# Cross-attention block on one core: the second half of the key slots is copied after batch 3's queries, and GpSimd waits for it at batch 8's keys

## The chip, the cores and the metric

The kernel runs on one core of a Trainium2 chip. Its time is the device time of one launch in microseconds (us). The engines of the core run side by side and meet at semaphores: TensorE (PE) multiplies matrices, VectorE (DVE) and ScalarE (ACT) work elementwise, GpSimd (POOL) works elementwise out of SBUF, SyncE (SP) here does nothing but issue DMA transfers. ScalarE issues some transfers too. All transfers run on the core's 16 DMA engines.

## The reference

One transformer block of 16 batches: 256 query rows and 64 context rows each, 128 channels, 16 heads of 8 channels.

```
xq, ctx = layer_norm(x), layer_norm(context)
q = xq @ q_w ;  k, v = split(ctx @ kv_w)
attn = softmax(where(mask, -max, q k^T / sqrt(8)))        # per batch and head, 256 x 64
x = x + (attn v) @ proj_w + proj_b
y = x + gelu(layer_norm(x) @ fc1_w + fc1_b) @ fc2_w + fc2_b
```

## The kernel before, in words

A head has only 8 channels, so a plain product would use 8 of PE's 128 rows. The kernel spreads queries and keys over "slots": the 128 partitions are four groups of R = 32 rows, the 16 heads are G = 4 groups of four heads. Slots 0 and 2 hold the high parts and 1 and 3 the low parts for keys; for queries the high part lies in slots 0 and 1, the low part in 2 and 3. A product over all four slots is then a product in full precision. The keys of all 16 batches are projected in two halves of 8 batches (512 columns each), split into a high part by ScalarE (semaphore `k_hi`) and a low part by VectorE (`k_split`), and copied from `khl` to `ks` by four DMAs of 256 KB a half: `key_slots(n)`, lines 262 to 270, each adding 16 to `ks_loaded[n]`.

Queries are made batch by batch: ScalarE normalises x (`xn`), PE transposes it (line 925), ScalarE copies it (`xt`), PE projects it, ScalarE rounds it to the high part (line 485, `qhi_done`) and VectorE forms the rest (line 729, `qlo_done`). `slots(b, turn)`, lines 272 to 283, waits for `qhi_done` and `qlo_done` and issues five DMAs of 128 KB: one into `qm[turn]` (queries for the maxima, 32 rows) and four into `qs[turn]`. A mask copy of 256 KB a batch goes into other rows of `qm`; SyncE issues those of batches 0 to 3, ScalarE the later ones (line 207, in the order of its own work).

For each batch PE forms rough scores from `km` (32 rows of keys) and `qm` to find each row's maximum (`scores_for_max`), VectorE takes the maxima (line 737), PE transposes them (line 951), and PE forms the final scores from `kbd` (all 128 rows) and `qs`, to which it adds mask and maximum through `qm`. ScalarE takes exponentials (line 552), PE weighs the values and sums, and so on. The order on each engine is written by hand in steps. Step i does the final scores of batch i, the scores for the maxima of batch i + 2, and the queries of batch i + 3. On PE step i is: two groups of final scores of batch i, the transposes of the maxima of i + 1, two groups of scores for the maxima of i + 2, then the rest in alternation with the transposes and the projection for batch i + 3. A wait holds up everything behind it on its engine. `scores_for_max` of batch b waits for `km_done`, for the bank that VectorE has read, and for `qm_loaded` of its turn, which counts the mask copy and the query copy.

GpSimd builds `km` for batch b + 1 and `kbd` for batch b in `prepare(b)` (lines 369 to 374), after PE's final scores of batch b - 1. So `prepare(3)` builds `km` for batch 4, and `prepare(7)` is the first that reads the second half of the keys, with `km` for batch 8.

SyncE's list is the order of all its copies: after the loads and the first key half come the slots of batches 0 and 1, two masks, the slots of batch 2, the second key half, the slots of batch 3, and then a loop over the slots of batches 4 to 15. After all batches an MLP over 8 chunks of rows ends the kernel.

Of the kernel before, what the change touches and what calls it, by code (L numbers as in the profile page):

```python
# [35 lines left out]
B, N, M, C = 16, 256, 64, 128  # L36
# [25 lines left out]
def ds(start, size):  # L62
    return bass.ds(start, size)


def xattn_block(nc, x, ctx_in, mask, mask_t, weights, vecs, rows, ident_in, hsel_in, vsel_in,
                rsel_in, ident_m_in, out):
    stack = ExitStack()
    with stack:
# [125 lines left out]
        def wait(eng, s, value):  # L195

            if not isinstance(value, int) or value > 0:
                eng.wait_ge(s, value)

        def value(eng, v):  # L200

            return v if isinstance(v, int) else eng.snap(v)

        def copy_mask(eng, b, turn):

            at, pair = M * (turn % 2), value(eng, (b - turn % 2) // 2)
            eng.dma_start(
                qm[turn][RM:P, :, :].bitcast(F32),
                maskt[at:at + M, ds(pair, 1), :].bitcast(F32).to_broadcast([M, G, N]))\
                .then_inc(qm_loaded[turn], 16)  # L210
# [33 lines left out]
        @block.sync  # L244
        def _(sp):

            for par in range(2):
                sp.sem_inc(yo_free[par], 16)
            xv = x.rearrange("b (t p) c -> p (b t) c", p=P)
            sp.dma_start(ident_m[RM:P, :], ident_m_in).then_inc(ld_i, 16)  # L250
            sp.dma_start(cs[:, :, :], ctx_in.rearrange("(u e) m c -> (e m) u c", e=2)).then_inc(ld_c, 16)
            sp.dma_start(xs[:, 0:XC[1], :], xv[:, 0:XC[1], :]).then_inc(ld_x[0], 16)
            sp.dma_start(vec[:, :], vecs).then_inc(ld_v, 16)
            sp.dma_start(ident[:, :], ident_in).then_inc(ld_v, 16)
            sp.dma_start(mkw[:, :, :], mask).then_inc(ld_k, 16)
            sp.dma_start(mktw[:, :], mask_t).then_inc(ld_t, 16)
            sp.dma_start(w[:, 0:W1], weights[:, 0:W1]).then_inc(ld_w, 16)
            sp.dma_start(xs[:, XC[1]:XC[2], :], xv[:, XC[1]:XC[2], :]).then_inc(ld_x[1], 16)
            sp.dma_start(w[:, W1:WCOLS], weights[:, W1:WCOLS]).then_inc(ld_f, 16)
            sp.dma_start(xs[:, XC[2]:XC[3], :], xv[:, XC[2]:XC[3], :]).then_inc(ld_x[2], 16)  # L260

            def key_slots(n):


                cols = slice(512 * n, 512 * n + 512)
                for part, done in enumerate((k_hi, k_split)):
                    sp.wait_ge(done, n + 1)
                    for s in (part, part + 2):
                        sp.dma_start(ks[R * s:R * s + R, :, cols].bitcast(F32), khl[:, part, cols].bitcast(F32))\
                          .then_inc(ks_loaded[n], 16)  # L270

            def slots(b, turn):


                for part, done in enumerate((qhi_done, qlo_done)):
                    sp.wait_ge(done, b + 1)
                    if part == 0:
                        sp.dma_start(qm[turn][0:R, :, :].bitcast(F32), qhl[turn % 2][:, 0, :].bitcast(F32))\
                          .then_inc(qm_loaded[turn], 16)
                    for s in range(2):  # L280
                        at = R * (2 * part + s)
                        sp.dma_start(qs[turn][at:at + R, :, :].bitcast(F32), qhl[turn % 2][:, part, :].bitcast(F32))\
                          .then_inc(qs_loaded[turn], 16)


            sp.wait_ge(zero_km, 2)

            def zero_place(turn):
                sp.dma_start(qm[turn][RX:RM, :, :].rearrange("p g n -> p (g n)").bitcast(F32),
                             km[0][RX:RM, :, :, :].rearrange("p g h m -> p (g h m)").bitcast(F32))\  # L290
                  .then_inc(qm_loaded[turn], 16)

            for b in range(2):
                zero_place(b)
            sp.wait_ge(mask_ready, 1)
            for b in range(2):
                copy_mask(sp, b, b)
            key_slots(0)
            for b in range(2, 4):
                zero_place(b)  # L300
            for b in range(2):
                slots(b, b)
            for b in range(2, 4):
                copy_mask(sp, b, b)
            slots(2, 2)
            key_slots(1)
            slots(3, 3)
            with sp.Fori(0, B // 4 - 1) as t:
                for e in range(4):
                    slots(4 * t + e + 4, e)  # L310

            ov = out.rearrange("b (t p) c -> p (b t) c", p=P)

            def store(j, par):
                first, ready = value(sp, CH * j), value(sp, j + 1)
                sp.wait_ge(y_done, ready)
                sp.dma_start(ov[:, ds(first, CH), :], yo[par][:, :, :]).then_inc(yo_free[par], 16)

            with sp.Fori(0, NCH // 2 - 1) as t:
                store(2 * t, 0)  # L320
                store(2 * t + 1, 1)
            store(NCH - 2, 0)

            for half in range(2):
                sp.wait_ge(y_done, NCH + half)
                t = CH // 2 * half
                sp.dma_start(ov[:, NT - CH + t:NT - CH + t + CH // 2, :], yo[1][:, t:t + CH // 2, :])\
                  .then_inc(yo_free[1], 16)

            sp.wait_ge(yo_free[0], 16 * (NCH // 2) + 16)  # L330
            sp.wait_ge(yo_free[1], 16 * (NCH // 2) + 32)
# [3 lines left out]
        def _(pool):  # L335
# [11 lines left out]
            def project_bias(b):  # L347

                nc.gpsimd.tensor_tensor(
                    x1[:, ds(TB * b, TB), :], xs[:, ds(TB * b, TB), :],  # L350
                    pb[:, :].unsqueeze(1).to_broadcast([P, TB, C]), ALU.add).then_inc(xb_done, 1)

            def k_for_max(b, par):

                nc.gpsimd.tensor_tensor(  # L355
                    km[par][0:R, :, :, :],
                    ks[0:R, :, ds(M * b, M)].bitcast(F32).unsqueeze(2).to_broadcast([R, G, HG, M]),
                    hsel[0:R, :].unsqueeze(1).unsqueeze(3).to_broadcast([R, G, HG, M]), ALU.mult)\
                    .then_inc(km_done, 1)

            def k_slots(b, par):

                nc.gpsimd.tensor_tensor(  # L363
                    kbd[par][:, :, :, :],
                    ks[:, :, ds(M * b, M)].bitcast(F32).unsqueeze(2).to_broadcast([P, G, HG, M]),
                    hsel[:, :].unsqueeze(1).unsqueeze(3).to_broadcast([P, G, HG, M]), ALU.mult)\
                    .then_inc(kbd_done, 1)

            def prepare(b, par):

                pool.wait_ge(t_mm, 4 * (b - 1))
                if not isinstance(b, int) or b + 1 < B:
                    k_for_max(b + 1, 1 - par)
                k_slots(b, par)

            def prepare_v(b, par):

                wait(pool, od_mm, b - 1)
                nc.gpsimd.tensor_tensor(
                    vbd[par][:, :, :, :],  # L380
                    vraw[:, ds(b, 1), :].rearrange("p o (q r) -> p (o q) r", q=G).unsqueeze(2)
                    .to_broadcast([P, G, 2, R]),
                    vsel[:, :, :].unsqueeze(1).to_broadcast([P, G, 2, R]), ALU.mult).then_inc(vbd_done, 1)
# [18 lines left out]
            prepare(2, 0)  # L402
            prepare_v(1, 1)
            project_bias(1)
            pool.wait_ge(ks_loaded[1], 64)
            with pool.Fori(0, (B - 4) // 2) as t:
                prepare(2 * t + 3, 1)
                prepare_v(2 * t + 2, 0)
                project_bias(2 * t + 2)
                prepare(2 * t + 4, 0)  # L410
                prepare_v(2 * t + 3, 1)
                project_bias(2 * t + 3)
            prepare(B - 1, 1)
            prepare_v(B - 2, 0)
            project_bias(B - 2)
# [806 lines left out]
```

## Time and profile before

| | us |
|---|---|
| median of 3 runs | 217.16 |
| lowest and highest | 215.64, 218.31 |
| the profiled execution | 215.99 |
| its span in the profile | 214.2 |
| PE busy | 176.4 |
| VectorE busy | 129.9 |
| ScalarE busy | 120.7 |
| GpSimd busy | 98.1 |
| attention loop on PE, about | 41 to 146 |

The profile's times count from the start of the span. "Issue" in the chain of waits is time in which an engine waited for nothing that the profile could name; a wait for a DMA can be hidden in it. DMA share is the mean busy share of the 16 DMA engines, and can read a little over 1 since packets overlap. PEclk is the clock granted to TensorE as a part of 2.4 GHz, so 0.50 is its 1.2 GHz level. A landing time counts from the start of a DMA's issue to its semaphore.

### The profile page before, as it was taken

Reading aid. Unit: us, or ns where it says so; the run is one execution under the profiler, and the core shown is the slowest. Engines: PE = TensorE matmul, PEld = TensorE weight load, DVE = VectorE, ACT = ScalarE, POOL = GpSimd, SP = SyncE. Lnnn points to the kernel's source line nnn. Section 1 sums busy time; section 2 is a strip of 40 time slices with the busy share of each in tenths; the row PEclk is TensorE's granted clock in tenths of the full one; section 3 lists DMA queues with packets and bytes.
Section 4 is the critical chain, followed back from the end, with each engine's and each line's share of the span. In section 5 each row is a group of like instructions: output and inputs, shape, how many; then the busy total and the mean of one; then the engine's idle time right before and its main releaser. Section 6 shows DMA issues by size and latency. Waiting matters only on the chain.

```text
span 214.2 us, 4526 instructions
## 1 busy us (share of the span) xinstructions
PE 176.4 (82%) x1500; PEld 146.6 (68%) x1500; DVE 129.9 (61%) x350; ACT 120.7 (56%) x245; POOL 98.1 (46%) x82
## 2 busy tenths in 40 slices
PE   0045819890699999999997898989989999999984
PEld 0033409890677778887776766866669889998884
DVE  4489836695356788677777766866768722432111
ACT  6135431773177778777776574673589753355400
POOL 5002039674098777789775785832004221022200
PEclk9999999998599999999999999999999999999999
DMA  4999998399847667875665752500000110111102
GB/s 115 233 338 233 226 213 183 94 141 125 133 121 158 132 145 140 171 166 135 125 131 132 171 122 63 117 0 0 5 0 0 52 50 8 41 49 52 49 21 77
DMA packets 26224, 23.93 MB, mean 112 GB/s; under 512 B 2320, under 2 KB 23952, under 8 KB 26208
## 3 DMA queue, kind: packets, MB, share of 16 engines
q1 hardware_dynamic: 22784, 20.28, 41.9%
q10 hardware_dynamic: 3264, 3.15, 8.0%
q0 software_dynamic: 160, 0.30, 0.9%
q8 instruction: 9, 0.15, 0.3%
q14 instruction: 7, 0.06, 0.1%
HBM read 4.32 MB, written 2.10 MB: 30 GB/s over the span
## 4 chain that ended last, share of the span: by engine, by line
PE 73%; DVE 8%; DMA 8%; issue 6%; ACT 3%; SPq 1%; POOL 1%; DVEq 0%; ACTq 0%; POOLq 0%
PE bank L892 68%; DMA ks<-khl 4%; DMA ident<-in_ident 4%; PE bank L925 2%; PE bank L951 2%; PE bank L1094 2%; DVE cn L697 1%; POOL km L355 1%; DVE stats L667 1%; DVE x L745 1%; ACT L602 1%; ACT pt L611 1%; DVE stats L762 0%; ACT xn L470 0%; DVE on L756 0%
## 5 line engine op out<-in xcount | busy, mean ns | idle before, releaser
L355 POOL TENSOR_TENSOR km<-ks,hsel 32x1024 fp32r<-32x1024 f32 x16 | 30.1, 1885 | 38.5 <-PE bank L892 25.9
L737 DVE TENSOR_REDUCE mc<-bank 128x8 f32<-128x512 f32 x64 | 40.8, 682 | 11.2 <-PE bank L892 11.2
L892 PE MATMUL bank<-km,qm 128*128 128x256 f32 x128 | 28.8, 335 | 14.7 <-issue 10.1
L552 ACT ACTIVATE pt<-bank 128x512 f32<-128x512 f32 x64 | 36.7, 597 | 5.9 <-PE bank L892 5.5
L892 PE MATMUL bank<-qs,kbd 128*128 128x256 f32 x128 | 34.7, 299 | 1.5 <-ACT vraw L532 0.6
L892 PE MATMUL bank<-qm,rsel 128*128 128x256 f32 x128 | 32.7, 283 | 0.0
L611 ACT ACTIVATE pt<-bank,b 128x512 f32<-128x512 f32 x32 | 21.8, 690 | 19.3 <-PE bank L892 19.2
L892 PEld LDWEIGHTS bank<-km,qm 128*128 128x128 f32 x128 | 20.4, 204 | 17.2 <-issue 16.2
L424 POOL TENSOR_TENSOR cs<-x,row 128x512 f32<-128x512 f32 x8 | 10.3, 1290 | 45.1 <-DVE cn L843 31.7
L892 PEld LDWEIGHTS bank<-w,pt 128*128 128x128 f32 x256 | 29.7, 192 | 1.6 <-issue 1.0
L892 PE MATMUL bank<-w,pt 128*128 128x128 f32 x256 | 29.9, 275 | 0.9 <-DVE cn L843 0.9
L363 POOL TENSOR_TENSOR kbd<-ks,hsel 128x1024 fp32r<-128x1024 f32 x16 | 30.2, 1886 | 1.0 <-PE bank L892 1.0
L892 PE MATMUL bank<-qs,w1hl 128*128 128x512 f32 x96 | 26.3, 409 | 0.8 <-DVE qs L835 0.8
L892 PEld LDWEIGHTS bank<-qs,kbd 128*128 128x128 f32 x128 | 24.6, 193 | 2.8 <-ACT vraw L532 0.8
L892 PEld LDWEIGHTS bank<-qm,rsel 128*128 128x128 f32 x128 | 24.6, 192 | 0.0
L892 PEld LDWEIGHTS bank<-qs,w1hl 128*128 128x128 f32 x96 | 16.8, 189 | 4.3 <-DVE qs L835 1.0
L745 DVE TENSOR_TENSOR x<-x,bank 128x256 f32 (+1 forms) x16 | 6.7, 421 | 17.7 <-PE bank L892 17.7
L892 PE MATMUL bank<-pt,vbd 128*32 128x256 f32 x256 | 17.1, 385 | 0.4 <-DVE on L756 0.4
L843 DVE TENSOR_TENSOR cn<-bank,cs 128x512 f32<-128x512 f32 x7 | 4.8, 692 | 20.5 <-PE bank L892 20.5
L892 PE MATMUL bank<-pt,vsel 128*32 128x256 f32 x256 | 16.8, 379 | 0.0
L470 ACT ACTIVATE xn<-xs,shift,rstd 128x128 f32<-128x128 f32 (+1 forms) x32 | 14.1, 494 | 3.4 <-DVE shift L662 2.7
L494 ACT ACTIVATE lnd<-bank 128x256 f32<-128x256 f32 x16 | 6.1, 384 | 16.4 <-PE bank L892 14.4
(92 smaller groups left out, 273.6 us busy)
## 6 DMA issues: line engine op xcount, KB each, us to landing
qs<-qhl SPq DMA_DIRECT2D x64, 128.0 KB, 3.9
qm<-maskt ACTq DMA_DIRECT2D x12, 256.0 KB, 3.9
ks<-khl SPq DMA_DIRECT2D x8, 256.0 KB, 6.9
qm<-qhl SPq DMA_DIRECT2D x16, 128.0 KB, 2.8
out<-cn SPq DMA_DIRECT2D x7, 256.0 KB, 2.3
xs<-in_x SPq DMA_DIRECT2D x2, 512.0 KB, 8.1
qm<-maskt SPq DMA_DIRECT2D x4, 256.0 KB, 6.3
cs<-in_ctx SPq DMA_DIRECT2D x1, 512.0 KB, 5.6
```

The costliest lines, as they stand in the source:

```text
L355: nc.gpsimd.tensor_tensor(km[par][0:R, :, :, :], ks[0:R, :, ds(M * b, M)].bitcast(F32).unsqueeze(2).to_broadcast([R, G, HG, M]), hsel[0:R, ...
L363: nc.gpsimd.tensor_tensor(kbd[par][:, :, :, :], ks[:, :, ds(M * b, M)].bitcast(F32).unsqueeze(2).to_broadcast([P, G, HG, M]), hsel[:, :].u ...
L424: nc.gpsimd.tensor_tensor(x1b[par][:, :, :], x1[:, ds(CH * j, CH), :], row[:, 1:2, :].to_broadcast([P, CH, C]), ALU.add).then_inc(x1b_done, 1)
L470: last = nc.scalar.activation(xn[par][:, t, :], xs[:, ds(TB * b + t, 1), :].squeeze(1), ACT.Identity, bias=shift[:, ds(NC + TB * b + t, 1) ...
L494: nc.scalar.activation(lnd[:, :], nd[:, N:2 * N], ACT.Ln).then_inc(ln_done, 1)
L552: nc.scalar.activation(pt[par][:, 2 * k:2 * k + 2, :], t_bank[k % 2][:, :].rearrange("p (j n) -> p j n", j=2), ACT.Exp, scale=SCALE).then_ ...
L611: nc.scalar.activation(gl[par][:, k, :], s_bank[k][:, :], ACT.Gelu, bias=b1[:, k:k + 1])\
L737: nc.vector.tensor_reduce(mc[par][:, t, RX + 8 * half:RX + 8 * half + 8], s_bank[k][:, :].rearrange("p (h m) -> p h m", m=M), AX.X, ALU.ma ...
L745: nc.vector.tensor_tensor(x1[:, ds(TB * b, TB), :], x1[:, ds(TB * b, TB), :], pj[:, 0:N].rearrange("p (t c) -> p t c", t=TB), ALU.subtract ...
L843: nc.vector.tensor_tensor(yo[par][:, :, :], t_bank[par][:, :].rearrange("p (t c) -> p t c", t=CH), x1b[par][:, :, :], ALU.add).then_inc(y_ ...
L892: return nc.tensor.matmul(o, lhsT, rhs, start=start, stop=stop, **kw)
L925: last = nc.tensor.transpose(misc[:, P * t:P * t + P], xn[par][:, t, :], ident[:, :])
```

## The change

In SyncE's list `slots(3, 3)` and `key_slots(1)` change places. On GpSimd the body of the loop becomes a function `two(first)`; it is written out for batches 2 to 5 ahead of the wait for `ks_loaded[1]`, and the loop behind the wait runs over the rest.

```diff
             slots(2, 2)
+            slots(3, 3)
             key_slots(1)
-            slots(3, 3)
             with sp.Fori(0, B // 4 - 1) as t:
...
             prepare(2, 0)
             prepare_v(1, 1)
             project_bias(1)
+
+            def two(first):
+                prepare(first + 1, 1)
+                prepare_v(first, 0)
+                project_bias(first)
+                prepare(first + 2, 0)
+                prepare_v(first + 1, 1)
+                project_bias(first + 1)
+
+            two(2)
+            two(4)
             pool.wait_ge(ks_loaded[1], 64)
-            with pool.Fori(0, (B - 4) // 2) as t:
-                prepare(2 * t + 3, 1)
-                prepare_v(2 * t + 2, 0)
-                project_bias(2 * t + 2)
-                prepare(2 * t + 4, 0)
-                prepare_v(2 * t + 3, 1)
-                project_bias(2 * t + 3)
+            with pool.Fori(0, (B - 8) // 2) as t:
+                two(2 * t + 6)
```

On SyncE, behind the slots of batch 2 (a minus is the order before, a plus the order now; L278 and L282 are a batch's slots, L269 the keys):

```order
+L278 DMA qm<-qhl 32x4x256 [waits qhi_done]
+L282 DMA qs<-qhl 32x4x256 x2
+L282 DMA qs<-qhl 32x4x256 [waits qlo_done]
+L282 DMA qs<-qhl 32x4x256
 L269 DMA ks<-khl 32x4x512 [waits k_hi]
 L269 DMA ks<-khl 32x4x512
 L269 DMA ks<-khl 32x4x512 [waits k_split]
 L269 DMA ks<-khl 32x4x512
-L278 DMA qm<-qhl 32x4x256 [waits qhi_done]
-L282 DMA qs<-qhl 32x4x256 x2
-L282 DMA qs<-qhl 32x4x256 [waits qlo_done]
-L282 DMA qs<-qhl 32x4x256
```

The five copies of batch 3 are now ahead of the four key copies, and behind the keys come the copies of batch 4, in the loop.

On GpSimd, from `prepare(2)` on, the order before (numbers are buffers, L355 builds `km`, L363 `kbd`):

```order
L355 TENSOR_TENSOR km1<-ks,hsel 32x1024 [waits t_mm]
L363 TENSOR_TENSOR kbd0<-ks,hsel 128x1024
L379 TENSOR_TENSOR vbd1<-vraw,vsel 128x256
L349 TENSOR_TENSOR x1<-xs,pb 128x256
L406 UNCONDITIONAL_BRANCH [waits ks_loaded1]
```

The same place now, up to the first of the four batches that are written out, and the last of them with the wait:

```order
L355 TENSOR_TENSOR km1<-ks,hsel 32x1024 [waits t_mm]
L363 TENSOR_TENSOR kbd0<-ks,hsel 128x1024
L379 TENSOR_TENSOR vbd1<-vraw,vsel 128x256
L349 TENSOR_TENSOR x1<-xs,pb 128x256
L355 TENSOR_TENSOR km0<-ks,hsel 32x1024 [waits t_mm]
L363 TENSOR_TENSOR kbd1<-ks,hsel 128x1024
L379 TENSOR_TENSOR vbd0<-vraw,vsel 128x256 [waits od_mm]
...
L379 TENSOR_TENSOR vbd1<-vraw,vsel 128x256 [waits od_mm]
L349 TENSOR_TENSOR x1<-xs,pb 128x256
L417 UNCONDITIONAL_BRANCH [waits ks_loaded1]
```

The wait for the second key half has moved from the entry of `prepare(3)` to that of `prepare(7)`, behind four more batches of work.

## Rows read from the trace of the kernel before

**Rows 1.** The page: busy us by engine, and the chain by engine.

```profile
span 214.2 us, 4526 instructions
PE 176.4 (82%) x1500; PEld 146.6 (68%) x1500; DVE 129.9 (61%) x350; ACT 120.7 (56%) x245; POOL 98.1 (46%) x82
PE 73%; DVE 8%; DMA 8%; issue 6%; ACT 3%; SPq 1%; POOL 1%; DVEq 0%; ACTq 0%; POOLq 0%
```

**Rows 2.** The chain in order of time: start us, us, what.

```profile
48.12 0.22 PE bank L951 x2
48.34 7.18 issue
55.52 2.05 PE bank L892 x8
```

**Rows 3.** Timeline of PE: start us, us, line, operation, count, [idle before <-releaser].

```profile
47.96 0.38 PE L951 MATMUL bank<-ident,mc 128*128 128x128 f32 x2
55.52 1.19 PE L892 MATMUL bank<-km,qm 128*128 128x256 f32 x4 [7.18 <-issue]
57.37 0.63 PE L925 MATMUL bank<-ident,xn 128*128 128x128 f32 x2
...
62.85 0.73 PE L892 MATMUL bank<-km,qm 128*128 128x256 f32 x4
...
69.14 0.73 PE L892 MATMUL bank<-km,qm 128*128 128x256 f32 x4
```

**Rows 4.** Timeline of POOL: the keys of batches 3 and 4.

```profile
45.65 1.89 POOL L355 TENSOR_TENSOR km<-ks,hsel 32x1024 fp32r<-32x1024 f32 x1 [1.44 <-PE bank L892]
59.25 1.88 POOL L355 TENSOR_TENSOR km<-ks,hsel 32x1024 fp32r<-32x1024 f32 x1 [8.49 <-PE bank L892]
```

**Rows 5.** Timeline of SyncE's issues: batch 2, keys, batch 3, batch 4.

```profile
39.83 2.54 SPq L282 DMA_DIRECT2D qs<-qhl  x4
42.41 2.55 SPq L269 DMA_DIRECT2D ks<-khl  x4
46.49 0.55 SPq L278 DMA_DIRECT2D qm<-qhl  x1
47.08 2.81 SPq L282 DMA_DIRECT2D qs<-qhl  x4
59.98 0.56 SPq L278 DMA_DIRECT2D qm<-qhl  x1
```

**Rows 6.** DMA issues in 46.4:50.2: count, KB each, median us to landing.

```profile
qm<-qhl SPq DMA_DIRECT2D x1, 128.0 KB, 8.9
```

**Rows 7.** The same view in 59.9:64.

```profile
qm<-qhl SPq DMA_DIRECT2D x1, 128.0 KB, 2.8
```

**Rows 8.** The tile ks in 42.4:45.

```profile
L269 SPq DMA_DIRECT2D ks<-khl x4: 601/604/611, 42.4 to 44.3; - x4
DMA to landing us min/median/max: 5.1/8.5/10.3
```

**Rows 9.** Stretches: us, busy (x) of PE, PEld, DVE, ACT, POOL, PEclk, DMA share, GB/s.

```profile
43.60:51.90 8.30, 4.74 (x39) 4.45 (x38) 7.68 (x18) 4.37 (x12) 5.72 (x5) 0.99 1.07 130
56.00:58.00 2.00, 2.00 (x11) 2.00 (x10) 1.29 (x2) 0.00 (x0) 0.00 (x0) 0.50 0.88 141
58.00:60.90 2.90, 2.90 (x34) 2.25 (x37) 1.61 (x3) 2.38 (x6) 1.65 (x1) 0.89 0.02 6
```

**Rows 10.** DMA in 43.9:51.9: all queues.

```profile
DMA packets 556, 1.03 MB, mean 129 GB/s; under 512 B 58, under 2 KB 64, under 8 KB 555
```

**Rows 11.** The page: queue, kind, packets, MB, share of 16 engines' span.

```profile
q8 instruction: 9, 0.15, 0.3%
```

**Rows 12.** DMA in 39.9:43.6: queue, packets, MB, share.

```profile
q1 hardware_dynamic: 675, 0.63, 70.6%
```

**Rows 13.** Timeline of ScalarE in 51:61 (ACTq issues the masks).

```profile
51.49 0.49 ACT L470 ACTIVATE xn<-xs,shift,rstd 128x128 f32<-128x128 f32 x1 [2.73 <-DVE shift L662]
51.50 0.73 ACTq L207 DMA_DIRECT2D qm<-maskt  x1
51.89 0.48 ACT L470 ACTIVATE xn<-xs,shift,rstd 128x128 f32<-128x128 f32 x1
52.39 0.60 ACT L552 ACTIVATE pt<-bank 128x512 f32<-128x512 f32 x1
58.03 0.38 ACT L477 ACTIVATE xt<-bank 128x256 f32<-128x256 f32 x1 [5.05 <-PE bank L925]
...
60.66 0.64 ACTq L207 DMA_DIRECT2D qm<-maskt  x1
```

**Rows 14.** DMA in 56:58.2: queue, packets, MB, share of 16 engines.

```profile
q10 hardware_dynamic: 264, 0.26, 71.4%
```

**Rows 15.** Stretches around the stall, columns as in rows 9.

```profile
55.50:58.60 3.10, 3.08 (x14) 3.10 (x15) 1.43 (x3) 0.56 (x2) 0.00 (x0) 0.50 0.77 123
48.30:51.80 3.50, 0.04 (x1) 0.00 (x0) 3.05 (x7) 0.69 (x2) 2.46 (x3) 1.00 1.06 123
51.80:55.50 3.70, 0.00 (x0) 0.01 (x1) 0.00 (x0) 1.17 (x3) 0.00 (x0) 0.50 1.10 152
```

**Rows 16.** DMA in 51.9:57.1: all queues.

```profile
DMA packets 887, 0.83 MB, mean 159 GB/s; under 512 B 91, under 2 KB 877, under 8 KB 887
```

**Rows 17.** DMA in 23.9:25.9: all queues.

```profile
DMA packets 231, 0.43 MB, mean 215 GB/s; under 512 B 24, under 2 KB 24, under 8 KB 231
```

**Rows 18.** DMA in 52.4:56: queue, packets, MB, share.

```profile
q1 hardware_dynamic: 623, 0.57, 111.7%
q10 hardware_dynamic: 1, 0.00, 0.2%
```

## The prediction, made before the changed kernel was run

> **What bounds the kernel now.** I read the page's shares first [rows 1]. TensorE (PE) is busy 82% of the span, no other engine over 61%, and PE carries 73% of the chain that ended last. I then read that chain in order of time [rows 2]. Around it stand short pieces of PE work; one piece is no work at all: 7.18 us of "issue" from 48.34 to 55.52, the longest piece in the attention loop. After it PE work follows PE work, one batch every 6.3 us. So a shift of the loop there goes through to the end of the kernel.
>
> PE's timeline [rows 3] says what stands behind the 7.18 us. The transposes of batch 2's maxima start at 47.96, and the next instruction is the score pass for the maxima of batch 3. It needs three things: its keys km, its queries qm, and a free bank. GpSimd began those keys at 45.65 and takes 1.89 us [rows 4], so they were ready at 47.5. The queries were issued by SyncE at 46.49 [rows 5] and landed 8.9 us later [rows 6], at 55.39, 0.13 us before PE moved. **The stall is the landing of one 128 KB copy.** The same copy for batch 4, issued at 59.98, landed in 2.8 us [rows 7], at 62.78, and PE read it at 62.85 with almost no slack.
>
> Why 8.9? Between 42.41 and 44.96 SyncE had issued the four key copies of the second half, 256 KB each [rows 5], which took 5.1 to 10.3 us to land [rows 8]. In 43.60:51.90 the DMA share is 1.07 at 130 GB/s, and it remains full until 58, then falls to 0.02 [rows 9]. In 43.9:51.9 nearly all packets are over 1 KB (556 packets, 1.03 MB, mean 129 GB/s) [rows 10]. These are the keys. Only from 51.9 does the queue come to batch 3.
>
> **The change part by part.** GpSimd's wait first. Before, it stood ahead of the keys of batch 4; those began at 59.25 after 8.49 us of idleness, released by PE [rows 4], not by the keys, which had landed by 54.6 (last issue about 44.3, at most 10.3 us [rows 5, 8]). The 8.49 us are the echo of PE's stall. Without the reordering this wait costs 0, and moving it gives 0. After the change the keys are issued at about 49.9 and, as worked out below, land by 62 or so; GpSimd asks for them at batch 8's keys, 4 batches of 6.3 us after batch 4's. Cover: over 15 us. The unrolled loop adds no arithmetic; its instructions are more program to fetch. All such fetches of the old kernel took 0.3% of the span [rows 11], 0.6 us, so I take 0, with 0.5 as the upper end.
>
> Now SyncE. It issues the same 16 + 64 + 8 slot copies; four are moved behind five.
>
> *Batch 3.* Its query copy is issued at the same 46.49, since it waits for ScalarE and not for the queue. What is in front of it now is only batch 2's slots. In 39.9:43.6 they moved 0.63 MB [rows 12], and with the keys gone the queue is then empty for about 3 us. The copy lands in 2.8 us, at 49.3. PE's stall shrinks from 7.18 to about 1.3 us. But PE soon meets other waits: ScalarE can prepare the queries of batch 4 only after VectorE's chain of scales ends at 51.4, its normalisation runs until 52.37 and its second exponential until 52.99 [rows 13]. Before, the transposes of batch 4 on PE began at 57.37, now at about 52.4: **5.0 us earlier**. PE would come to the scores of batch 4 at about 57.4 to 57.9 instead of 62.85 (5.5 us after those transposes before).
>
> *Batch 4.* Here the keys are now. SyncE is through with batch 3 at 49.89 [rows 5] and issues the keys directly. Batch 2's slots moved their last bytes 1.2 us after their issue ended (42.37, 43.6), so batch 3's do at 51.1. Then the keys take the engines for 8.3 us (43.60 to 51.90) [rows 9]. ScalarE's mask copy of batch 4 is issued at 51.50, as before [rows 13], in the midst of the keys; its 264 packets took 71.4% of 2.2 us, that is 1.6 us [rows 14]. So the engines are occupied until 51.1 + 8.3 + 1.6 = 61.0. The query copy of batch 4 will be issued early, at about 55 (52.99 plus the 1.95 us that lie between the copy at 58.03 and the issue at 59.98 [rows 13, 5]), but it stands behind all this. An idle queue gives a landing 1.8 us after its first bytes (issued 59.98, packets from 61.0 [rows 9], landed 62.78); a full one 3.5 us (first at 51.9, landed 55.39). So it lands at 62.8 to 64.5; I take 63.7, the middle, because its queue is full behind it but no longer holds four slot copies of one burst. PE starts it at about 63.7 instead of 62.85: **0.85 us later than before**. The stall has not gone, it has moved: some 6 us at batch 4.
>
> The same result from the other side: all these bytes must pass ahead of batch 4's scores in both kernels. Before, the engines worked without a gap from 42 to 57.8. Now they stand idle between 43.6 and 47.4 or so, and finish the same work 3 us later.
>
> *The clock.* In 48.30:51.80 PE did 0.04 us of work at 1.00; in 51.80:55.50 and, already working, in 55.50:58.60 the granted clock was 0.50 [rows 15], the 1.2 GHz level; afterwards 1.00. From batch 3's scores to batch 4's took 62.85 - 55.52 = 7.33 us, from there to batch 5's 69.14 - 62.85 = 6.29 [rows 3]. The slow start is worth 1.04 us. The new stall is about as long, so this price falls after 63.7 again, while the comparison point already holds it: **+1.04 us**.
>
> Sum for the likeliest: +0.85 + 1.04 = **+1.9 us**. Behind it the queue carries batch 4's slots and mask: 0.83 MB passed in 5.2 us [rows 16], until about 66.5, and batch 5's copy is issued at 63.7 + 4.5 (55.52 to 59.98) = 68.2. So the stall doesn't repeat. The profiled execution took 215.99 us, giving 217.9; it is 1.17 below the median of the three, 217.16. Against the median: **219.1**. Bounds from 62.8 and 64.5 alone: +1.0 and +2.7, so 218.2 to 219.9, and with fetching 220.4.
>
> **Rivals.**
>
> *B, the keys go faster.* The first half of the keys passed in 23.9:25.9 at 215 GB/s, with the same packet size [rows 17]. At that rate 1.05 MB take 4.9 us instead of 8.3, the engines are free at 57.6, the copy lands at 59.4 to 61.1, and batch 4 starts 1.75 to 3.45 us earlier; of the clock's 1.04 us some or none returns. That gives -0.7 to -3.4 us: 213.7 to 216.5. For it: other work on the chip is different by then. Against: in the second half, with the same predecessor (a batch's slots), the rate was 130 GB/s over 8 us while PE was at work and while it stood. 15%.
>
> *C, slower: the mask copies overtake.* ScalarE has its own queue (q10). If the two queues shared the engines packet by packet, the mask of batch 5, issued around 55.7 (0.68 us after batch 4's queries, as 60.66 after 59.98), would get its 1.6 us out of the 5 us before 61.0, ahead of the queries in SyncE's queue. Landing 64.4 to 66.1, with the clock +2.6 to +4.3 us: 219.8 to 221.5. It decides against the old kernel from the first microsecond, and is slower by 2% only at its upper end. Against it: the mask copy issued at 51.50 had 1 packet in 52.4:56, beside 623 of q1 [rows 18], and 264 in 56:58.2. Requests were served in order of issue, whichever engine sent them. 12%.
>
> The Trainium skill ("DMA: Bandwidth & Descriptors", on queues, rings and completion order) says that each DMA engine takes turns between queue rows, a packet at a time. This trace does not agree, with 1 packet beside 623; by that rule the sum would be rival C's.
>
> *D, it does what it appears to do: no late copy.* If the queries of batch 4 did not wait behind the keys, they would land 2.8 us after 55, at 57.8, when PE comes to them: 62.85 - 57.9 = 5.0 us, and the clock stays at 1.00. 212.2. For it speaks only that batch 4's landing in the old profile was 2.8; that queue was empty. 6%.
>
> **The numbers.** Likeliest case A (stall moved by one batch) 67%, B 15%, C 12%, D 6%. About 2% (4.3 us) is what a measurement of this kernel can tell from no change; the three runs alone span 2.7 us. Faster by over 2% is D: 0.06. Slower by over 2% (over 221.5) takes C's upper half and A's upper end with such a spread: 0.10. Within: 0.84. The range leaves out D and the upper tip of C and includes B: 214.0 to 221.3. Case A alone, with 0.3% for the spread of runs: 217.5 to 221.0.
>
> **What would show it.** In the profile of the changed kernel: PE's score pass of batch 3 at 49.3 to 50 (batch 3's copy lands in under 3.5 us); the transposes of batch 4 at 52.4; a new "issue" piece in the chain of about 6 us, ending at 62.8 to 64.5, with batch 4's qm copy taking some 8 to 9 us; 2 KB packets at 120 to 130 GB/s from 51 to 59.5; clock 0.50 until about 3 us after PE resumes; GpSimd never waiting for ks after batch 3. I am wrong if the keys pass in 5 us (B), if q10 packets appear among the keys before their turn for batch 5 (C), if batch 4's copy lands in 3 us (D), or if the first stall does not shrink because something other than the keys delayed it.

## The result and the profile after

| | before | changed |
|---|---|---|
| median of 20 runs each, us | 216.46 | 217.59 |
| ratio, 95% interval | 1 | 1.0062 (1.0035 to 1.0089) |
| difference, us | | +1.3 (+0.8 to +1.9) |

The changed kernel is slower by a little, under 2%. The ratios here and below leave out the executions that took over 1.5% more than the fastest of their kernel; the profiled executions of the changed kernel (220.33 us) and of the one without the keys (214.0 us) are such, so I read places and lengths from them, and not the sum. The attention loop of the changed kernel starts 0.71 us later than in the old profile (batch 3's queries are issued at 47.20 instead of 46.49). "In the old profile's time" below means with 0.71 us taken off.

The page, in the same form as [rows 1]:

```profile
span 218.5 us, 4502 instructions
PE 176.5 (81%) x1500; PEld 146.0 (67%) x1500; DVE 130.2 (60%) x350; ACT 120.9 (55%) x245; POOL 97.8 (45%) x82
PE 63%; DMA 13%; DVE 13%; ACT 4%; issue 3%; SPq 2%; POOL 1%; ACTq 0%; DVEq 0%; POOLq 0%
```

The work is the same to 0.1 us on PE. In the chain, DMA has gone from 8% to 13%, issue from 6% to 3%: the stall now has a name. The chain in order of time (start us, us, what), the answer to [rows 2]:

```profile
54.57 0.41 issue
55.04 0.39 ACT qhl L491
55.45 8.79 DMA qm<-qhl
64.36 2.07 PE bank L898 x8
```

The copy of batch 4's queries, issued at 55.45, took 8.79 us and PE waited for it. PE's timeline, the answer to [rows 3]:

```profile
50.11 0.71 PE L898 MATMUL bank<-km,qm 128*128 128x256 f32 x4 [1.06 <-issue]
53.24 0.41 PE L931 MATMUL bank<-ident,xn 128*128 128x128 f32 x2 [1.95 <-ACT xn L476]
58.02 0.38 PE L957 MATMUL bank<-ident,mc 128*128 128x128 f32 x2
64.36 1.22 PE L898 MATMUL bank<-km,qm 128*128 128x256 f32 x4 [5.95 <-DMA qm<-qhl]
72.55 0.74 PE L898 MATMUL bank<-km,qm 128*128 128x256 f32 x4
```

The stall of 7.18 us ahead of batch 3's scores has shrunk to 1.06 us. The transposes of batch 4 begin at 53.24, 52.53 in the old profile's time, where they were at 57.37. Then PE stands for 5.95 us ahead of batch 4's scores, which begin at 63.65 in the old profile's time instead of 62.85. Five microseconds were won and given back within one batch, with 0.8 us on top.

The stretches around it, columns as in [rows 9]:

```profile
44.90:48.20 3.30, 3.30 (x29) 3.25 (x28) 3.23 (x11) 2.55 (x7) 1.83 (x1) 1.00 0.03 5
51.60:60.20 8.60, 5.17 (x54) 3.76 (x54) 4.71 (x12) 6.32 (x14) 5.28 (x4) 1.00 1.07 127
61.80:64.30 2.50, 0.00 (x0) 0.00 (x0) 0.00 (x0) 0.00 (x0) 0.00 (x0) 0.50 1.11 191
64.30:68.60 4.30, 4.24 (x19) 4.16 (x19) 1.98 (x3) 1.29 (x3) 0.38 (x1) 0.50 0.66 113
68.60:72.50 3.90, 3.90 (x49) 2.81 (x48) 1.61 (x4) 2.52 (x7) 3.90 (x3) 1.00 0.45 102
```

First row: from 44.9 to 48.2 the DMA engines do nothing (share 0.03); in the old kernel the keys ran then. Second row: the keys, share 1.07 at 127 GB/s, beside busy engines. From 61.8 on the clock is at 0.50, and it comes back at 68.6, 4.2 us after PE began again. GpSimd's keys for batch 4 are released by PE, and not by a copy:

```profile
54.59 1.89 POOL L355 TENSOR_TENSOR km<-ks,hsel 32x1024 fp32r<-32x1024 f32 x1 [3.11 <-PE bank L898]
```

### The profile page after: what moved, and what is told of

Read it like the earlier page. It is cut to its first block, busy times and chain, and to the rows that moved or that the text cites. A ratio compares the mean times of both kernels' runs of the same rounds, so it can differ in the third digit from the quotient of the medians.

```text
span 218.5 us, 4502 instructions
## 1 busy us (share of the span) xinstructions
PE 176.5 (81%) x1500; PEld 146.0 (67%) x1500; DVE 130.2 (60%) x350; ACT 120.9 (55%) x245; POOL 97.8 (45%) x82
## 4 chain that ended last, share of the span: by engine, by line
PE 63%; DMA 13%; DVE 13%; ACT 4%; issue 3%; SPq 2%; POOL 1%; ACTq 0%; DVEq 0%; POOLq 0%
PE bank L898 59%; DMA qm<-qhl 6%; DMA ks<-khl 4%; DMA ident<-in_ident 4%; DVE mc L743 2%; PE bank L1100 1%; PE bank L931 1%; DVE stats L673 1%; PE bank L957 1%; DVE cn L703 1%; DVE sa L655 1%; ACT pt L558 1%; POOL km L355 1%; DVE x L751 1%; ACT L608 1%
## 5 line engine op out<-in xcount | busy, mean ns | idle before, releaser
L355 POOL TENSOR_TENSOR km<-ks,hsel 32x1024 fp32r<-32x1024 f32 x16 | 30.1, 1883 | 43.8 <-PE bank L898 29.6
L363 POOL TENSOR_TENSOR kbd<-ks,hsel 128x1024 fp32r<-128x1024 f32 x16 | 30.1, 1884 | 1.0 <-PE bank L898 1.0
```

The costliest lines, as they stand in the source:

```text
L355: nc.gpsimd.tensor_tensor(km[par][0:R, :, :, :], ks[0:R, :, ds(M * b, M)].bitcast(F32).unsqueeze(2).to_broadcast([R, G, HG, M]), hsel[0:R, ...
L363: nc.gpsimd.tensor_tensor(kbd[par][:, :, :, :], ks[:, :, ds(M * b, M)].bitcast(F32).unsqueeze(2).to_broadcast([P, G, HG, M]), hsel[:, :].u ...
```

## The experiments

Ten kernels were run. The column "us" is the difference: the ratio of each to the kernel before on the same chip, less one, times the median of the kernel before there (215.1 to 216.1 us).

| kernel | ratio (95%) | us |
|---|---|---|
| only SyncE's part | 1.0098 (1.0055 to 1.0140) | +2.1 |
| only GpSimd's part | 0.9973 (0.9925 to 1.0021) | -0.6 |
| the change without the keys | 0.9717 (0.9633 to 0.9801) | -6.1 |
| keys one batch later still | 1.0240 (1.0146 to 1.0334) | +5.2 |
| before, PE kept busy in the stall | 0.9934 (0.9899 to 0.9968) | -1.4 |
| keys in rows of 1 KB | 0.9999 (0.9960 to 1.0038) | 0.0 |
| keys spread, whole copies | 0.9882 (0.9833 to 0.9932) | -2.5 |
| keys spread, half copies | 0.9755 (0.9709 to 0.9801) | -5.3 |
| the same, GpSimd as before | 0.9784 (0.9698 to 0.9869) | -4.7 |
| halves of the keys swapped | 1.0102 (1.0056 to 1.0148) | +2.2 |

### Only SyncE's part

```diff
             slots(2, 2)
+            slots(3, 3)
             key_slots(1)
-            slots(3, 3)
```

> SyncE's list as in the change (batch 3's slots ahead of the keys), GpSimd as before, so that it waits for the second key half ahead of batch 4's km. Theory (the queue decides: the late copy moves from batch 3 to batch 4): the keys land at about 61, km of batch 4 is ready at about 63, when batch 4's queries land anyway at 63 to 64; time +1.3 us against the kernel before, as the whole change, within 0.5. Rival (GpSimd's wait is now what PE waits for): km ready 1.5 us or more behind the queries, time +3 us or more, and PE's idle piece ends at km of batch 4.

+2.1 us (+1.2 to +3.0), more than the +1.3 expected, but an interval that holds it and overlaps the whole change's. The chain:

```profile
54.05 8.50 DMA qm<-qhl
```

and GpSimd's timeline:

```profile
60.48 1.88 POOL L355 TENSOR_TENSOR km<-ks,hsel 32x1024 fp32r<-32x1024 f32 x1 [10.65 <-DMA ks<-khl]
```

GpSimd now does wait 10.65 us for the keys. But its km of batch 4 is ready at 62.36, and batch 4's queries land at 62.55. In this profile the two waits end 0.2 us apart and the queries land last, so the later wait in the change saves next to nothing beside this queue. The cost is SyncE's.

### Only GpSimd's part

The loop's unrolling and the later wait, with SyncE's list as before.

> GpSimd as in the change (four batches written out, wait for the keys ahead of batch 8's km), SyncE's list as before. Theory: the wait cost nothing where it stood, the 8.49 us of idleness on GpSimd are the echo of PE's stall; time 0.0 us within 0.3 against before. Rival (the wait held something): 1 us or more faster.

-0.6 us (-1.6 to +0.5): no difference that can be told, though the interval reaches the rival's 1 us. The trace decides. PE stands as before, and GpSimd's idle time ahead of batch 4's km is as long as before and ended by PE:

```profile
53.32 1.19 PE L898 MATMUL bank<-km,qm 128*128 128x256 f32 x4 [7.27 <-issue]
61.79 0.72 PE L898 MATMUL bank<-km,qm 128*128 128x256 f32 x4
57.15 1.88 POOL L355 TENSOR_TENSOR km<-ks,hsel 32x1024 fp32r<-32x1024 f32 x1 [8.68 <-PE bank L898]
```

The stall is 7.27 us (7.18 before), GpSimd's idle time 8.68 (8.49 before). The wait held nothing. The two rows of PE will be needed again: from batch 3's scores to batch 4's it took 8.47 us here, with the same order of work that took 7.33 in [rows 3].

### The change without the keys

```diff
             slots(3, 3)
-            key_slots(1)
...
-            pool.wait_ge(ks_loaded[1], 64)
```

(and GpSimd reads the keys of batches 8 to 15 from the columns of the first half, so the output is not the reference's)

> The change without the four copies of the second key half and without the wait for them; GpSimd reads the keys of batches 8 to 15 from the columns of the first half, so the attention of these batches is computed with other keys. Theory: both late copies go, batch 3's and batch 4's queries land in about 2.8 us, PE reaches batch 4's scores at 57.5 instead of 62.85, the clock does not fall; time -5 us (-4.3 to -6) against before. Rival (the stall has another cause, the keys only share it): -2 us or less, and an idle piece of over 3 us remains in the chain.

-6.1 us (-7.9 to -4.3); -5 was expected (-4.3 to -6). PE, and a stretch with the columns of [rows 9]:

```profile
48.48 0.71 PE L899 MATMUL bank<-km,qm 128*128 128x256 f32 x4 [1.05 <-issue]
51.62 0.66 PE L932 MATMUL bank<-ident,xn 128*128 128x128 f32 x2 [1.96 <-ACT xn L477]
58.95 0.72 PE L899 MATMUL bank<-km,qm 128*128 128x256 f32 x4
51.60:57.00 5.40, 5.38 (x36) 3.85 (x40) 1.94 (x4) 3.24 (x7) 3.36 (x2) 0.50 0.34 91
```

Batch 4's scores begin without a wait, and ahead of batch 3's 1.05 us are left. So the keys' passage through the DMA engines is the cause of the rest of the stall, at batch 3 in the old kernel and of all of it at batch 4 in the new one. It also says what there was to win. One part of the expectation failed: the granted clock did fall, to 0.50 from 50.3 to 57.0, though PE had stood for no longer than 1.96 us at a time since 44.

### Keys one batch later still

```diff
             slots(3, 3)
+            slots(4, 0)
             key_slots(1)
-            with sp.Fori(0, B // 4 - 1) as t:
+            for e in range(1, 4):
+                slots(e + 4, e)
+            with sp.Fori(1, B // 4 - 1) as t:
```

> As the change, but the keys are issued one batch later still, behind the slots of batch 4 (the first turn of SyncE's loop is written out). Theory (what is paid is the time in which the DMA engines stand idle before the keys come): the engines are idle from about 52.7 to 56 as well, the keys run from 62 to 70.3, batch 5's queries land at 73.7 to 75.4 instead of being used at 69.14, the clock's slow start of 1.04 us follows; time +5.6 to +7.3 us against before, stall at batch 5 of about 10 us. Rival (moving the keys costs a fixed amount wherever they stand, the clock's): +1.3 us, as the change.

+5.2 us (+3.2 to +7.2). The stall is at batch 5:

```profile
57.53 0.74 PE L901 MATMUL bank<-km,qm 128*128 128x256 f32 x4
70.79 1.22 PE L901 MATMUL bank<-km,qm 128*128 128x256 f32 x4 [6.76 <-DMA qm<-qhl]
78.80 0.74 PE L901 MATMUL bank<-km,qm 128*128 128x256 f32 x4
```

The fixed price of the rival is out: a second move costs more than the first. But the expectation put the landing at 73.7 to 75.4 and a stall of 10 us; it landed at 70.57 (issued 60.75, 9.82 us), and +5.2 is a little under the +5.6 to +7.3 expected. Of the 3.1 us between the landings a mask is 1.6 [rows 14]: I had counted the mask of batch 6 ahead of batch 5's queries, where it comes behind them, since ScalarE issues a mask after it has made the queries. At least a part of the rest is the start of the keys, which I had put at 62: in 60:61 of this trace 0.19 MB passed, nearly all in the 2 KB packets of the keys. Direction and order of size hold.

### PE kept busy in the stall

```diff
+                if isinstance(i, int) and i == 1:
+                    pe.wait_ge(s_red, 9)
+                    for _ in range(6):
+                        mm(s_bank[0][:, :], ident[:, :], w[:, 0:512], True, True)
                 for k in range(2):
                     if has(i + 2):
                         scores_for_max(i + 2, k, ahead)
```

> The kernel before with six extra products of 128x512 on PE (identity by weights, into the bank that batch 3's first scores overwrite), placed in the stall ahead of batch 3's scores; the output is as before. They take about 6 us of the 7.18 us in which PE waited. Theory (the slow start of the clock is a price of its own, 1.04 us): the granted clock stays at 1.00 past 55.5, from batch 3's scores to batch 4's it takes 6.3 us instead of 7.33; time -1.0 us against before (-0.7 to -1.3). Rival (that interval is long for another reason, the DMA queue or VectorE): no change within 0.3 us, though the clock stays up.

-1.4 us (-2.2 to -0.7). The stretches, columns as in [rows 9]:

```profile
47.60:52.80 5.20, 5.20 (x13) 1.99 (x11) 3.08 (x7) 1.85 (x4) 2.48 (x3) 1.00 1.06 123
52.80:54.86 2.06, 0.01 (x2) 0.03 (x1) 0.00 (x0) 0.00 (x0) 0.00 (x0) 1.00 1.13 173
54.86:60.80 5.94, 5.94 (x62) 4.67 (x62) 3.24 (x6) 3.69 (x9) 3.63 (x2) 1.00 0.62 127
```

Six products that nobody reads make the kernel faster, by a little more than the 1.0 us expected: the clock stays at 1.00 through the stall, and from batch 3's scores to batch 4's it takes 5.97 us (54.86 to 60.83) instead of 7.33, with the same work. That is 1.36 us, and not the 1.04 of the prediction. The slow start of the clock is a price of its own.

### Keys in rows of 1 KB

```diff
+                        for at in range(512 * n, 512 * n + 512, 512 if n == 0 else 256):
+                            cols = slice(at, at + (512 if n == 0 else 256))
                             sp.dma_start(ks[R * s:R * s + R, :, cols].bitcast(F32), khl[:, part, cols].bitcast(F32))\
```

> As the change, but each of the four key copies is issued as two of 256 columns, so rows of 1 KB instead of 2 KB, same place, same bytes. Theory 1 (the rate depends on the row's size: slots pass at 160 to 170 GB/s, keys at 126 to 130): the keys take 6.3 us instead of 8.3, batch 4's queries land 2 us earlier, time -0.7 us against before (2 us less than the change). Theory 2 (the rate depends on what is copied, not on the size of a row): the keys take 8.3 us again, SyncE's four additional issues cost nothing; time +1.3 us against before, as the change.

0.0 us (-0.9 to +0.8): theory 1's -0.7 lies in the interval, theory 2's +1.3 doesn't. But the rate is not theory 1's. The keys alone, in 50.5:53:

```profile
DMA packets 381, 0.35 MB, mean 140 GB/s; under 512 B 39, under 2 KB 381, under 8 KB 381
```

140 GB/s instead of 127: the size of a row is a small part of it, and not the reason why keys are slower than slots. Batch 4's copy landed in 6.63 us instead of 8.79. About half of these 2.2 us is the rate: counted from the first issue of the keys, the copy landed after 12.73 us (48.85 to 61.58) instead of 13.87 (50.37 to 64.24). The other half is no gain: SyncE needs 5.74 us to issue eight copies where it needed 2.54 for four, and so issues batch 4's copy 1.0 us later behind the keys.

ScalarE issued batch 4's mask at 50.69, in the midst of these eight issues. It also passed in their midst, with more key copies behind it. Queues in 54:54.8:

```profile
q10 hardware_dynamic: 107, 0.11, 114.8%
q1 hardware_dynamic: 9, 0.00, 3.1%
```

### Keys spread over the idle times

```diff
+            key_piece(0, 0)
             slots(2, 2)
+            key_piece(0, 2)
             slots(3, 3)
-            key_slots(1)
+            key_piece(1, 1)
+            key_piece(1, 3)
```

> GpSimd as in the change. SyncE's list: one key copy (256 KB), slots of batch 2, one key copy, slots of batch 3, two key copies, slots of batch 4. Theory (the DMA engines stand idle from 37.4 to 40.1, from 43.6 to 47.4 and from 52.7 to 55.9; a key copy takes 2.1 us): the first two copies are free, the last two need 4.2 us where 3.2 are free, batch 4's queries land about 1 us late, at about 59; the large stall is gone, time -4 us against before (-3 to -5). Rival (keys cost their time wherever they stand, since a batch's own copies are late by it): +0 to -2 us.

-2.5 us (-3.6 to -1.5): less than the -4 expected, and the middle is outside its range (-3 to -5). No idle piece is left ahead of batch 4's scores, which begin at 58.46; batch 4's copy landed in 3.5 us. The version with halves:

```diff
+            key_pieces(0, 2)
             slots(2, 2)
+            key_pieces(2, 5)
             slots(3, 3)
-            key_slots(1)
+            key_pieces(5, 8)
```

> GpSimd as in the change. The key copies as eight of 128 KB (rows of 1 KB): two ahead of batch 2's slots, three behind them, three behind batch 3's slots. Theory: 2.1 us, 3.1 us and 3.1 us of keys in gaps of 2.7, 3.7 and 3.2 us; no query copy is late, time -5 us against before (-4 to -6), at or a little below the kernel with whole copies and as fast as the kernel without the keys. Rival (the additional issues on SyncE, 0.6 us each, delay the slots behind them): 1 us or more slower than with whole copies.

-5.3 us (-6.3 to -4.3), 2.45% faster than the kernel before and within the interval of the kernel without the keys. PE, and the landing of batch 4's copy:

```profile
51.07 0.41 PE L940 MATMUL bank<-ident,xn 128*128 128x128 f32 x2 [1.91 <-ACT xn L485]
57.60 0.72 PE L907 MATMUL bank<-km,qm 128*128 128x256 f32 x4
63.88 0.74 PE L907 MATMUL bank<-km,qm 128*128 128x256 f32 x4
```

```profile
qm<-qhl SPq DMA_DIRECT2D x1, 128.0 KB, 2.8
```

The same bytes, now in gaps in which the engines had stood: 2.8 us to landing, no wait, one batch in 6.28 us. How much of the 2.8 us between the two versions is the finer cut isn't shown. From batch 3's scores to batch 4's the first took 10.53 us (47.93 to 58.46) and the second 9.61 (47.99 to 57.60), neither with a wait for a copy, and the first with the slower clock: 0.51 in 50.2:56.8, where the second had 0.54 in 52:54 and 0.61 in 54:56, and 1.00 around it.

With the same list and GpSimd as in the kernel before:

> SyncE's list as in the fastest kernel so far (eight key copies of 128 KB: two ahead of batch 2's slots, three behind them, three behind batch 3's), GpSimd as in the kernel before, so that it waits for all keys ahead of batch 4's km. Theory: the last keys land at about 54.5, GpSimd is asked for km of batch 4 at about 53, so it is late by 1 to 2 us of which PE, which needs km at 57.6, sees 0; time -5 us against before, as with the later wait. Rival (the later wait is now what pays): 1 us or more slower than with it, -4 us or less gained.

-4.7 us (-6.5 to -2.8).

```profile
54.11 1.88 POOL L364 TENSOR_TENSOR km<-ks,hsel 32x1024 fp32r<-32x1024 f32 x1 [4.90 <-DMA ks<-khl]
```

GpSimd waits 4.90 us for the keys, is ready with km at 55.99, and PE asks for it at 58.56. The intervals of the two overlap: the later wait may be worth something here, but it isn't shown.

### Halves of the keys swapped

```diff
-                cols = slice(512 * n, 512 * n + 512)
+                cols = slice(512 - 512 * n, 1024 - 512 * n)
```

(and likewise where `khl` is written and where GpSimd reads `ks`)

> As the change, but the two halves of the keys have changed places in both tiles (khl and ks): the keys of batches 0 to 7 lie in columns 512 to 1023, those of 8 to 15 in 0 to 511; GpSimd reads them there (its loop starts one turn later, that turn is written out). Order, sizes and times of issue as in the change. In the kernel before the first half passed at 215 GB/s, the second at 126 to 130. Theory 1 (the rate hangs on where the columns lie): now the first half passes at 130, the second at 215; batch 4's queries land 3 us earlier, time -1.5 us against before. Theory 2 (the rate hangs on when the copies run and what stands around them): 215 and 126 as before, time +1.3 to +2 us, as the change.

+2.2 us (+1.2 to +3.2). DMA in 23.9:25.9, the first half:

```profile
DMA packets 247, 0.46 MB, mean 231 GB/s; under 512 B 26, under 2 KB 26, under 8 KB 247
```

and in 51:57, the second:

```profile
DMA packets 404, 0.73 MB, mean 122 GB/s; under 512 B 48, under 2 KB 48, under 8 KB 404
```

The first half is fast and the second slow in either place. That the columns decide is out.

## Why the prediction was right, and where it missed

*The cause of the stall, and that it would move.* Right, and shown: without the keys it goes, but for 1.05 us (-6.1 us), and with the queue's part alone it moves (+2.1 us) as with the whole change. Less regular than the prediction has it is the loop behind it: three of the last steps of the old profile take 7.61, 7.08 and 7.76 us instead of 6.3, those of the changed one 7.62, 7.07 and 7.96, so they absorb nothing of the shift.

*GpSimd's wait, 0 us.* Right within what can be measured (-0.6, interval with 0). After the change its idle time ahead of batch 4's km is 3.11 us and ended by PE, no longer by anything that the keys hold up.

*Batch 3 early, 5.0 us won.* The first stall was to be 1.3 us and is 1.06; the transposes of batch 4 were to begin at 52.4 and begin at 52.53 in the old profile's time.

*Batch 4's copy, landing at 63.7.* In the old profile's time it landed 8.79 us after 54.74, at 63.53, and PE began at 63.65. The keys took 8.3 to 8.6 us for the 8.3 of the sum: 127 GB/s over the stretch above.

*The clock, +1.04 us.* This term is mis-sized. I took it from one execution, as 7.33 - 6.29, and the two intervals don't hold the same work. The old profile, columns as in [rows 9]:

```profile
55.52:62.85 7.33, 7.33 (x63) 6.07 (x63) 3.35 (x7) 3.81 (x9) 3.60 (x2) 0.79 0.50 103
62.85:69.14 6.29, 6.29 (x67) 5.16 (x67) 4.47 (x10) 4.75 (x12) 5.68 (x6) 1.00 0.75 155
```

The second has four more products on PE, the first projection of an attention's result. With PE kept busy both run at 1.00, and the first takes 5.97 us and the second 6.30:

```profile
54.86 0.71 PE L892 MATMUL bank<-km,qm 128*128 128x256 f32 x4 [2.05 <-issue]
60.83 0.74 PE L892 MATMUL bank<-km,qm 128*128 128x256 f32 x4
67.13 0.74 PE L892 MATMUL bank<-km,qm 128*128 128x256 f32 x4
```

So the price in the old profile was 7.33 - 5.97 = 1.36 us, and 8.47 - 5.97 = 2.50 with only GpSimd's part, where the order of work is the same. Behind the stall at batch 4 the step took 8.19 us in the changed kernel (64.36 to 72.55), 7.82 with only SyncE's part, 7.61 with 1 KB rows and 7.83 with swapped halves; against 6.29 that is 1.3 to 1.9. With the keys later still it was 8.01, or 1.7. The price is 1.3 to 2.5 us and varies from one execution to the next. And the clock comes back 4.2 us after PE resumes, not 3.

*The sum, +1.9 us.* Measured +1.3 (+0.8 to +1.9). That it came out near is in part luck. The terms as these two profiles have them give 0.80 + 1.90 = 2.7 us; with an equal price in both kernels they give 63.65 - 55.52 - 5.97 = 2.16, a little over the interval, though inside those of the two other kernels with the same order of copies (+2.1 and +2.2). Why the median moved less isn't shown. One execution of each kernel, with a price that varies by 1.2 us, can't settle a half to one microsecond.

*The time, 219.1 us.* Measured 217.59, inside the range for case A with its spread (217.5 to 221.0), but under its lower bound of 218.2 without it. Of the 1.5 us, 0.70 is the starting point: the median of three was 217.16, that of twenty 216.46.

*Rival B, the keys go faster.* Fell in the trace: 127 GB/s. Why the first half goes at 215 to 231 GB/s stays open. Row size explains 127 to 140, and the columns nothing.

*Rival C, the masks overtake.* They didn't. The mask of batch 4 was issued at 52.22, when the last key copy was being issued, and the mask of batch 5 at 56.13, 0.7 us behind batch 4's queries. Queues in the changed kernel, first in 51.9:60.2, while the keys ran, then in 60.3:61.9, then in 61.9:63:

```profile
q1 hardware_dynamic: 567, 1.03, 105.6%
q10 hardware_dynamic: 9, 0.01, 1.0%
q10 hardware_dynamic: 235, 0.23, 110.5%
q1 hardware_dynamic: 9, 0.01, 2.0%
q1 hardware_dynamic: 217, 0.21, 105.5%
q10 hardware_dynamic: 17, 0.01, 4.7%
```

The keys passed first, then batch 4's mask, then batch 4's queries; the mask of batch 5 came after these (in 63.9:64.3 its queue moved 81 packets and SyncE's none). The requests of both queues were served in order of issue, as also in the kernel with 1 KB rows, where the mask passed in the midst of the keys. By the turn-taking that the Trainium skill ("DMA: Bandwidth & Descriptors", on queues, rings and completion order) describes, the masks would have shared the engines with the keys; this trace doesn't agree either, with 9 packets beside 567.

*Rival D, no late copy.* Fell for this kernel, since the keys stood in front. The kernel with spread halves measured -5.3 us, about what D had priced (-5.0), though not with the clock at 1.00 throughout, as D had it.

## What to carry to other kernels

A transfer that is moved behind the urgent one in a queue doesn't vanish; it stands in front of the next urgent one, and the time in which the engines now idle is added to it. Ask when the DMA engines are idle and how long, and cut the large transfer to pieces that fit there, ahead of the work that will need the queue. An early arrival that is worth 5 us can be worth nothing at the next meeting point, so follow the path for two or three steps past the wait that is removed.

## What the runs showed of the hardware

PE's stall cost more than its length. After it the granted clock was 0.50 for some microseconds of work, worth 1.3 to 2.5 us; six useless products in the gap (5.2 us of PE) kept it at 1.00 and made the kernel 1.4 us (0.7 to 2.2) faster. Without the long stall the clock wasn't always 1.00 either: it was 0.50 in 51.6:57.0 of the kernel without the keys, where PE had waited 1.05 and 1.96 us. The same SBUF-to-SBUF copy, with packets of 2 KB, ran at 215 and 231 GB/s in 23.9:25.9, and at 119 to 137 GB/s in nearly all stretches read after 43 us (187 in 60:61 of the kernel with the keys one batch later still). PE busy or idle made little of that: 133 GB/s in 44:48 of the old profile, with PE busy throughout, and 125 in 48.5:50.6, with PE idle.
